# The side sum of three probability tiles by DMA instead of VectorE, and GpSimd's attention program unrolled

## The chip, the cores and the metric

The kernel runs on one core of a Trainium2 chip. The metric is the device time of one execution in microseconds (us); lower is better. Times of the parts come from one profiled execution.

## What is computed

A transformer block with modulation by `c` (adaptive layer norm), on x of 2 x 2048 x 512 in float32: attention with 16 heads of 32, then a gated feed-forward network with a Hadamard transform.

```
mod = silu(c) @ wmod                          # six vectors: sa, ca, ga, sb, cb, gb
h = layernorm(x) * (1 + ca) + sa
q, k, v = split(h @ Wqkv.T)                   # 2 batches x 16 heads, 2048 tokens, 32 wide
attn = softmax(q @ k.T / sqrt(32))            # 2048 x 2048 for each of the 32 heads
x = x + ga * ((attn @ v) @ Wproj.T + bproj)
h = layernorm(x) * (1 + cb) + sb
x = x + gb * (fwht(silu(h @ W1.T) * (h @ W3.T)) @ W2.T)
```

The change concerns the softmax's denominators: the sum of exp(score - maximum) over the 2048 keys, for each query and head.

## The kernel before

The program runs five stages one after the other: `prepare` (weights), `project_qkv`, `attend`, `project_out` and `feed_forward`. The change is in `attend`, which handles 32 heads (2 batches x 16) in turn. There is no scheduler: each engine has its own written-out program, and semaphores order the engines against each other.

For one head, keys lie in 16 tiles of 128 (`kt`, 0 to 15) on the partitions and all 2048 queries along the free dimension. TensorE makes the scores of a key tile (`score`, L811) into two halves of `pexp`; ACT exponentiates each half into `prob` (L903), a ring of 8 tiles of 128 x 2048 float32 (1 MB each, slot `kt % 8`); TensorE multiplies the tile by V (`weigh`, L820). Beside this TensorE makes the next head's scores once more, 64 pieces of 128 x 512 for the maxima alone (`maximum`, L798, into three banks of `pmax`), and VectorE reduces each piece (`maxima`, L960). The row of maxima goes through `mrow` and two small DMAs (`max_row`, L732) into the stacked q operand before the next head's first score.

The denominators are added up in two steps. First, over the key tiles, elementwise: tiles 0 to 3, 4 to 7 and 8 to 12 by GpSimd into three tiles `gsum` (`head`, L999, ten adds of 128 x 2048 per head), and tiles 13 to 15, the side sum, by VectorE into `ssum` (`side_add`, L948, eight adds of 128 x 512, put between the reductions at the places `SIDE_AT`). Then over the 128 partitions: TensorE multiplies each of the four sums by ones (`unit`, L836). These units of head g stand in the first three steps of head g + 1, in the order `UNIT_ORDER`, the side unit last, at the end of the step of tile 2. TensorE's order within a head is a table: each string of `STEPS` belongs to one key tile, M for a maximum matmul, q for a score matmul, P for `weigh`, U for a unit, T for the turning of the maxima.

```
STEPS = (["MqMqMqMqUM", "qMqqMqU", "MUqMqMqqU", "MqMqPMqMqM"] + ["PMqMqMqMqM"] * 4 + ["PMqMqMqMq"] * 6
         + ["PqqqqT", "PMqMqMqMqM"])
```

After the side unit ACT copies the sums (`sumo`, L917), SP moves them through memory (L738 to L746) and VectorE inverts them (L935); a head later GpSimd multiplies the head's context by the inverses (`divide`, L1009) and SP stores it (L753). SP also loads q, k and v of the head three further on (L721 to L724) as soon as a head's last `weigh` is done.

A slot of the ring is written again by ACT eight tiles later, after waiting for the add that read it last. Counters that start with credit (`credits`) let the first round pass.

Of the kernel before, what the change touches and what calls it, by code (L numbers as in the profile page):

```python
# [602 lines left out]
GROUPS = ((0, 1, 2, 3), (4, 5, 6, 7), (8, 9, 10, 11, 12))  # L603
ADDS = sum(len(g) - 1 for g in GROUPS)
SIDE = (13, 14, 15)
PIECES = QJ
SIDE_ADDS = (len(SIDE) - 1) * PIECES
SIDE_AT = (5, 5, 5, 6, 9, 10, 11, 13)


UNIT_ORDER = (0, 1, 2, "side")
# [21 lines left out]
def attend(nc, keep, scratch):  # L633
# [11 lines left out]
    with ExitStack() as ctx:  # L645
# [19 lines left out]
        mx = sb("mx", [P, KT])  # L665
        mrow = sb("mrow", [KT, 2, P], F32R)
        ones = sb("ones", [P, HD])
        mark = sb("mark3", [P, 11])
        pexp = ctx.enter_context(nc.psum_tensor("pexp", [P, 2, HALF], F32))
        pmax = ctx.enter_context(nc.psum_tensor("pmax", [P, MR, TOK], F32))  # L670
        pctx = ctx.enter_context(nc.psum_tensor("pctx", [P, TOK], F32))
# [12 lines left out]
        pv_done = sem("b_pv_done")  # L684
        unit_done = sem("b_unit_done")
        add_done = sem("b_add_done")
        side_done = sem("b_side_done")
        ctx_read = sem("b_ctx_read")
        sum_read = sem("b_sum_read")
# [18 lines left out]

        def exists(g):

            return not isinstance(g, int) or g < HEADS

        with nc.Block() as block:

# [73 lines left out]
            def _(pe):  # L788
# [35 lines left out]
                def unit(g, n):  # L824

                    k = UNIT_ORDER[n]
                    if n == 0:
                        pe.wait_ge(ctx_read, g + 2)
                    if k == "side":
                        pe.wait_ge(side_done, SIDE_ADDS * (g + 2))  # L830
                        src = ssum[:, :]
                    else:
                        pe.wait_ge(add_done, ADDS + ADDS * g + adds_until(GROUPS[k][-1]))
                        src = gsum[:, k, :]
                    for j in range(QJ):
                        last = pe.matmul(pctx[j * HD:(j + 1) * HD, :], ones[:, :], src[:, j * TOK:(j + 1) * TOK],  # L836
                                         start=(n == 0), stop=(n == UNITS - 1))
                    last.then_inc(unit_done, 1)
# [49 lines left out]

            @block.scalar
            def _(act):  # L890
                def exps(g, kts):
                    for kt in kts:

                        act.wait_ge(pv_done, KT * g + kt + 1)
                        old = (kt - RING) % KT
                        back = 0 if kt >= RING else 1
                        if old in SIDE:
                            act.wait_ge(side_done, SIDE_ADDS * (g + 1 - back) + PIECES * max(SIDE.index(old), 1))
                        else:
                            act.wait_ge(add_done, ADDS + ADDS * g - ADDS * back + adds_until(old))  # L900
                        for half in range(2):
                            act.wait_ge(scores, QJ * (KT * g + kt) + 2 * half + 2)
                            act.activation(prob[:, kt % RING, half * HALF:(half + 1) * HALF], pexp[:, half, :],  # L903
                                           ACT.Exp, scale=SCALE).then_inc(exp_done, 1)

                def step(g, i, r):
                    par = r % 2
                    exps(g, range(LEAD, KT))

                    act.wait_ge(out_done[par], 16 + OUTS * (2 * i + r // 2))  # L910
                    act.wait_ge(pv_done, RING + KT * (g + 1))
                    act.activation(ctxo[:, par, :], pctx[:, :], ACT.Copy).then_inc(ctx_read, 1)
                    if exists(g + 1):
                        exps(g + 1, range(LEAD))
                    act.wait_ge(unit_done, UNITS + UNITS * (g + 1))
                    act.wait_ge(sum_out, 16 + 16 * g)
                    act.activation(sumo[:, :], pctx[:, :], ACT.Copy).then_inc(sum_read, 1)  # L917

                exps(0, range(LEAD))
                heads(act, step)  # L920

            @block.vector
            def _(dve):
                dve.memset(ones[:, :], 1.0).then_inc(ones_set, 1)

                credits = ((exp_done, 2), (pv_done, RING), (unit_done, UNITS), (add_done, ADDS),
                           (side_done, SIDE_ADDS), (ctx_read, 1),
                           (sum_read, 1), (divided, 2), (sum_out, 16), (out_done[0], 16), (out_done[1], 16))
                for i, (free, n) in enumerate(credits):
                    dve.memset(mark[:, i:i + 1], 0.0).then_inc(free, n)  # L930

                def invert(g):
                    dve.wait_ge(sum_in, 16 * (g + 1))
                    dve.wait_ge(rec_out, 16 * g)
                    dve.reciprocal(recc[:, :], sumc[:, :]).then_inc(inverted, 1)  # L935

                def side_add(g, n):

                    m, piece = n // PIECES + 1, n % PIECES
                    cols = slice(piece * S // PIECES, (piece + 1) * S // PIECES)  # L940
                    if piece == 0:
                        dve.wait_ge(exp_done, 2 * KT * g + 2 * SIDE[m] + 4)
                    if n == 0:
                        dve.wait_ge(unit_done, UNITS * g + UNIT_ORDER.index("side") + 1)
                    if m > 1:
                        dve.wait_ge(side_done, SIDE_ADDS * (g + 1) + n - PIECES + 1)
                    a = prob[:, SIDE[0] % RING, cols] if m == 1 else ssum[:, cols]
                    dve.tensor_tensor(ssum[:, cols], a, prob[:, SIDE[m] % RING, cols], ALU.add).then_inc(side_done, 1)  # L948

                def maxima(g, old=None):  # L950

                    for u in range(NM):
                        if old is not None:
                            for n, at in enumerate(SIDE_AT):
                                if at == u:
                                    side_add(old, n)
                        if u == NM // 2 and old is not None:
                            invert(old)
                        dve.wait_ge(mm_max, g * NM + u + 1)
                        dve.tensor_reduce(mxp[:, u // QJ, u % QJ:u % QJ + 1], pmax[:, u % MR, :], X,  # L960
                                          ALU.max).then_inc(mx_done, 1)
                    dve.wait_ge(mx_done, (g + 1) * NM)
                    dve.tensor_reduce(mx[:, :], mxp[:, :, :], X, ALU.max).then_inc(mx_all, 1)
                    dve.wait_ge(mx_turned, g + 1)
                    dve.wait_ge(m_row, 32 * g)
                    dve.tensor_scalar(mrow[:, HI, :], pmax[0:KT, TURN_BANK, 0:P], -1.0, None, ALU.mult).then_inc(m_split, 1)
                    dve.wait_ge(m_split, 2 * g + 1)
                    dve.scalar_tensor_tensor(out=mrow[:, LO, :], in0=pmax[0:KT, TURN_BANK, 0:P], scalar=-1.0,
                                             in1=mrow[:, HI, :], op0=ALU.mult, op1=ALU.subtract).then_inc(m_split, 1)

                maxima(0)
                maxima(1)
                maxima(2, 0)
                with dve.Fori(3, HEADS) as g:
                    maxima(g, g - 2)
                for n in range(SIDE_ADDS):
                    side_add(HEADS - 2, n)
                invert(HEADS - 2)
                for n in range(SIDE_ADDS):
                    side_add(HEADS - 1, n)  # L980

                dve.wait_ge(sum_read, HEADS + 1)
                dve.wait_ge(divided, HEADS + 1)
                dve.reciprocal(recb[:, :], sumo[:, :]).then_inc(last_inverted, 1)

            @block.gpsimd
            def _(pool):
                def head(g):
                    n = 0
                    for k, grp in enumerate(GROUPS):  # L990
# [3 lines left out]
                        for m, kt in enumerate(grp[1:]):  # L994
                            pool.wait_ge(exp_done, 2 * KT * g + 2 * kt + 4)
                            a = prob[:, grp[0] % RING, :] if m == 0 else dst
                            if m:
                                pool.wait_ge(add_done, ADDS + ADDS * g + n)
                            pool.tensor_tensor(dst, a, prob[:, kt % RING, :], ALU.add).then_inc(add_done, 1)  # L999
                            n += 1  # L1000

                def divide(g, n, par):

# [6 lines left out]

                pool.memset(kst[KR:KR + 2, :, :].bitcast(F32), 1.0).then_inc(stack_ones, 1)
                head(0)
                with pool.Fori(0, HEADS // 2 - 1) as n:
                    head(2 * n + 1)
                    divide(2 * n, n, 0)
                    head(2 * n + 2)
                    divide(2 * n + 1, n, 1)
                head(HEADS - 1)
                divide(HEADS - 2, HEADS // 2 - 1, 0)
                divide(HEADS - 1, HEADS // 2 - 1, 1)  # L1020


# [627 lines left out]
```

## Time and profile before

| | us |
|---|---|
| median of 3 runs | 3666.14 (3663.75 to 3666.16) |
| the profiled execution: span | 3659.7 |
| attention stage, about | 398 to 2434 of the span |
| TensorE busy | 3380.2 (92%) |
| VectorE busy | 2250.1 (61%) |
| GpSimd busy | 1631.5 (45%) |
| ACT busy | 1501.8 (41%) |

The span reaches from the first to the last instruction of the profiled execution; the median of the runs lies 6.4 us above it. Shares are means over the whole program; in the attention stage GpSimd and VectorE are busier than these shares say, since GpSimd does nothing in the feed-forward stage. PE is TensorE, PEld its weight loads, DVE VectorE, POOL GpSimd, SPq SP's queue. A granted clock of 1.00 is 2.4 GHz, 0.50 is 1.2 GHz.

### The profile page before, as it was taken

What the parts mean: (1) busy time and instruction counts of PE and PEld (TensorE: products, weight loads), DVE (VectorE), ACT (ScalarE), POOL (GpSimd) and SP (SyncE); (2) the same over time, 40 slices, a digit from 0 to 9 for tenths busy, and PEclk for the clock granted to TensorE, in tenths of its full rate; (3) what the DMA queues carried; (4) which work ended last, traced back from release to release, by engine and by line L of the source; (5) the groups of instructions that cost most, each with busy time, mean ns of one, the idle gap of its engine ahead of it and who ended that gap; (6) DMA issues with size and microseconds to landing.
All of it is one profiled execution on the core that took longest, in us unless ns stands there. A gap on an engine that the chain in (4) does not pass through costs nothing. (4 is left out here: it accounts for less than half of the span.)

```text
span 3659.7 us, 49188 instructions
## 1 busy us (share of the span) xinstructions
PE 3380.2 (92%) x15988; PEld 2120.2 (58%) x15988; DVE 2250.1 (61%) x3415; ACT 1501.8 (41%) x1845; POOL 1631.5 (45%) x421
## 2 busy tenths in 40 slices
PE   5899799999999999999998999868799999999998
PEld 3688444444444444444444444337688888888887
DVE  5434588788888787887887888849232332232332
ACT  3333155455555554545554555544332222222221
POOL 5000087778777786877787778754000000000000
PEclk7999699899999998989998989989899999999999
DMA  6465512111111111121212120036421211211211
GB/s 218 141 196 155 126 31 50 31 44 37 47 35 43 35 38 43 30 50 31 50 30 51 30 50 10 10 112 241 142 91 59 67 44 58 67 55 44 67 58 32
DMA packets 123677, 251.31 MB, mean 69 GB/s; under 512 B 24066, under 2 KB 41730, under 8 KB 112580
## 3 DMA queue, kind: packets, MB, share of 16 engines
q1 hardware_dynamic: 122180, 244.11, 22.6%
q0 software_dynamic: 1280, 4.20, 0.3%
q8 instruction: 150, 2.46, 0.3%
q14 instruction: 67, 0.55, 0.0%
HBM read 167.51 MB, written 80.21 MB: 68 GB/s over the span
## 5 line engine op out<-in xcount | busy, mean ns | idle before, releaser
L960 DVE TENSOR_REDUCE mxp<-pmax 128x1 f32<-128x512 f32 x2048 | 1281.2, 681 | 309.9 <-PE pmax L798 306.0
L903 ACT ACTIVATE prob<-pexp 128x1024 f32<-128x1024 f32 x1024 | 1006.9, 1023 | 785.6 <-PE pexp L811 780.6
L999 POOL TENSOR_TENSOR gsum<-gsum,prob 128x2048 f32<-128x2048 f32 x224 | 1031.3, 4604 | 124.8 <-ACT prob L903 109.6
L798 PE MATMUL pmax<-kst,qst 96*128 96x512 f32 x2048 | 918.5, 455 | 93.8 <-DVE mxp L960 59.5
L811 PE MATMUL pexp<-qst,kst 98*128 98x512 f32 x2048 | 820.1, 417 | 0.5 <-ACT prob L903 0.5
L798 PEld LDWEIGHTS pmax<-kst,qst 96*128 96x128 f32 x2048 | 410.3, 200 | 681.5 <-DVE mxp L960 469.0
L999 POOL TENSOR_TENSOR gsum<-prob 128x2048 f32<-128x2048 f32 x96 | 440.7, 4591 | 368.8 <-ACT prob L903 368.8
L820 PE MATMUL pctx<-prob,v 128*32 128x512 f32 x4096 | 549.6, 621 | 0.0
L811 PEld LDWEIGHTS pexp<-qst,kst 98*128 98x128 f32 x2048 | 405.1, 200 | 144.5 <-ACT prob L903 47.0
L1540 DVE TENSOR_TENSOR hid<-sil,pl 128x512 f32<-128x512 f32 x128 | 87.9, 687 | 639.5 <-PE pl L51 632.2
L51 PE MATMUL pg<-h2f,w 128*128 128x512 f32 x1536 | 371.6, 391 | 1.0 <-issue 1.0
L51 PE MATMUL pof<-w,gs 128*128 128x512 f32 x1536 | 370.3, 390 | 0.0
L51 PE MATMUL pl<-h2f,w 128*128 128x512 f32 x1536 | 369.1, 389 | 0.0
L51 PEld LDWEIGHTS pg<-h2f,w 128*128 128x128 f32 x1536 | 289.9, 189 | 61.8 <-issue 1.6
L51 PEld LDWEIGHTS pl<-h2f,w 128*128 128x128 f32 x1536 | 288.6, 188 | 59.9
L51 PEld LDWEIGHTS pof<-w,gs 128*128 128x128 f32 x1536 | 287.4, 188 | 59.0
L1465 ACT ACTIVATE sil<-pg 128x512 f32<-128x512 f32 x128 | 76.6, 598 | 443.6 <-PE pg L51 443.6
L1471 ACT ACTIVATE gs<-hid 128x512 fp32r<-128x512 f32 x128 | 80.9, 632 | 325.0 <-DVE hid L1540 325.0
L820 PEld LDWEIGHTS pctx<-prob,v 128*32 128x32 f32 x4096 | 88.3, 110 | 188.5 <-issue 152.3
L948 DVE TENSOR_TENSOR ssum<-prob 128x512 f32<-128x512 f32 x128 | 178.1, 1431 | 28.2 <-ACT prob L903 28.2
L51 PE MATMUL ps_qkv<-ht,wqk 128*128 128x512 f32 x768 | 183.9, 399 | 4.2 <-DVE ht L574 4.2
L948 DVE TENSOR_TENSOR ssum<-ssum,prob 128x512 f32<-128x512 f32 x128 | 181.7, 1423 | 0.0
(111 smaller groups left out, 1973.0 us busy)
## 6 DMA issues: line engine op xcount, KB each, us to landing
w<-w_scratch SPq DMA_DIRECT2D x128, 256.0 KB, 2.6
qst<-q_scratch SPq DMA_DIRECT2D x96, 256.0 KB, 4.0
kst<-k_scratch SPq DMA_DIRECT2D x96, 256.0 KB, 6.2
xin<-in_L_attn_query_dram SPq DMA_DIRECT2D x16, 1024.0 KB, 8.2
q_scratch<-obq SPq DMA_DIRECT2D x32, 512.0 KB, 5.0
k_scratch<-obq SPq DMA_DIRECT2D x32, 512.0 KB, 3.6
v_scratch<-vst SPq DMA_DIRECT2D x8, 1024.0 KB, 5.7
v<-v_scratch SPq DMA_DIRECT2D x32, 256.0 KB, 6.7
```

The source lines that it names most:

```text
L51: last = pe.matmul(out, stationary(a, c), moving(b, c), start=start and i == 0, stop=stop and i == n - 1)
L798: pe.matmul(pmax[:, u % MR, :], qst[0:KR, slot, qt * P:(qt + 1) * P], kst[0:KR, slot, kc * TOK:(kc + 1) * TOK], start=True, stop=True).the ...
L811: pe.matmul(pexp[:, half, j * TOK:(j + 1) * TOK], kst[:, slot, kt * P:(kt + 1) * P], qst[:, slot, q0:q0 + TOK], start=True, stop=True).the ...
L820: last = pe.matmul(pctx[j * HD:(j + 1) * HD, :], v[:, slot, kt, :], prob[:, kt % RING, j * TOK:(j + 1) * TOK], start=(kt == 0), stop=(kt = ...
L903: act.activation(prob[:, kt % RING, half * HALF:(half + 1) * HALF], pexp[:, half, :], ACT.Exp, scale=SCALE).then_inc(exp_done, 1)
L948: dve.tensor_tensor(ssum[:, cols], a, prob[:, SIDE[m] % RING, cols], ALU.add).then_inc(side_done, 1)
L960: dve.tensor_reduce(mxp[:, u // QJ, u % QJ:u % QJ + 1], pmax[:, u % MR, :], X, ALU.max).then_inc(mx_done, 1)
L999: pool.tensor_tensor(dst, a, prob[:, kt % RING, :], ALU.add).then_inc(add_done, 1)
L1465: act.activation(sil[:, :], pg[:, h % 2, :], ACT.Silu).then_inc(silu, 1)
L1471: act.activation(gs[:, h % 2, HI, :], hid[:, :], ACT.Copy).then_inc(g_hi, 1)
L1540: dve.tensor_tensor(hid[:, :], sil[:, :], pl[:, h % 2, :], ALU.mult).then_inc(prod, 1)
```

## The change

The copy of tile 13 into `ssum` becomes a DMA that ACT issues (`side_copy`) after the exponentials of tile 13; tiles 14 and 15 are added onto `ssum` by two accumulating DMAs that GpSimd issues after its ten adds of the head, each over the whole 128 x 2048 tile, the first after the copy has landed and the second after the first has landed. VectorE's `side_add` goes. The ring's slots of tiles 13, 14 and 15 are freed by the copy and by the two accumulations (`freed`). GpSimd's loop over pairs of heads is written out for all 32 heads, and ACT's loop over groups of four heads begins one group later, with the first group written out.

```diff
-PIECES = QJ
-SIDE_ADDS = (len(SIDE) - 1) * PIECES
-SIDE_AT = (5, 5, 5, 6, 9, 10, 11, 13)
+SIDE_ADDS = 16 * (len(SIDE) - 1)
...
                     if k == "side":
-                        pe.wait_ge(side_done, SIDE_ADDS * (g + 2))
+                        pe.wait_ge(side_done, SIDE_ADDS * (g + 1))
                         src = ssum[:, :]
...
+                def freed(g, kt):
+
+                    if kt == SIDE[0]:
+                        act.wait_ge(side_copied, 16 * (g + 1))
+                    else:
+                        act.wait_ge(side_done, SIDE_ADDS * g + 16 * SIDE.index(kt))
+
+                def side_copy(g):
+
+                    act.wait_ge(exp_done, 2 * KT * g + 2 * SIDE[0] + 4)
+                    act.wait_ge(unit_done, UNITS * g + UNIT_ORDER.index("side") + 1)
+                    act.dma_start(ssum[:, :], prob[:, SIDE[0] % RING, :]).then_inc(side_copied, 16)
+
...
+                        if kt == SIDE[0]:
+                            side_copy(g)
...
-                def side_add(g, n):
-
-                    m, piece = n // PIECES + 1, n % PIECES
...
-                    dve.tensor_tensor(ssum[:, cols], a, prob[:, SIDE[m] % RING, cols], ALU.add).then_inc(side_done, 1)
...
                     for u in range(NM):
-                        if old is not None:
-                            for n, at in enumerate(SIDE_AT):
-                                if at == u:
-                                    side_add(old, n)
...
                             pool.tensor_tensor(dst, a, prob[:, kt % RING, :], ALU.add).then_inc(add_done, 1)
                             n += 1
+                    for m, kt in enumerate(SIDE[1:]):
+                        pool.wait_ge(exp_done, 2 * KT * g + 2 * kt + 4)
+                        if m == 0:
+                            pool.wait_ge(side_copied, 16 * (g + 1))
+                        else:
+                            pool.wait_ge(side_done, SIDE_ADDS * g + 16 * m)
+                        pool.dma_start(ssum[:, :], prob[:, kt % RING, :], accum_op=ALU.add).then_inc(side_done, 16)
...
                 head(0)
-                with pool.Fori(0, HEADS // 2 - 1) as n:
-                    head(2 * n + 1)
-                    divide(2 * n, n, 0)
-                    head(2 * n + 2)
-                    divide(2 * n + 1, n, 1)
-                head(HEADS - 1)
-                divide(HEADS - 2, HEADS // 2 - 1, 0)
+                for g in range(HEADS - 1):
+                    head(g + 1)
+                    divide(g, g // 2, g % 2)
                 divide(HEADS - 1, HEADS // 2 - 1, 1)
```

How this moves the instructions is seen at two places. The first is GpSimd's program for one head; the rows name the line, the operation, the written and read tiles, and the semaphores waited for. Before, at the end of the program, where it is written out, it is this:

```order
L999 TENSOR_TENSOR gsum<-prob 128x2048 [waits b_exp_done,b_unit_done]
L999 TENSOR_TENSOR gsum<-gsum,prob 128x2048 [waits b_add_done,b_exp_done] x3
L1009 TENSOR_TENSOR ctxo<-ctxo,recb 128x512 [waits b_ctx_read,b_rec_in]
```

And after the change, for the same adds of a head and the divide behind them:

```order
L1000 TENSOR_TENSOR gsum<-prob 128x2048 [waits b_exp_done,b_unit_done]
L1000 TENSOR_TENSOR gsum<-gsum,prob 128x2048 [waits b_add_done,b_exp_done] x3
L1008 DMA ssum<-prob 128x2048 [waits b_side_copied,b_exp_done]
L1008 DMA ssum<-prob 128x2048 [waits b_side_done,b_exp_done]
L1017 TENSOR_TENSOR ctxo<-ctxo,recb 128x512 [waits b_ctx_read,b_rec_in]
L1000 TENSOR_TENSOR gsum<-prob 128x2048 [waits b_exp_done,b_unit_done]
```

The two accumulating DMAs stand behind the last add of the head and ahead of the divide; the second waits for the first, and the next head's first add stands behind both.

The second place is VectorE's maxima of head 2, the first that carried the side adds of an earlier head (head 0):

```order
-L960 TENSOR_REDUCE mxp<-pmax 128x1 x5
-L948 TENSOR_TENSOR ssum<-prob 128x512 x3
-L960 TENSOR_REDUCE mxp<-pmax 128x1
-L948 TENSOR_TENSOR ssum<-prob 128x512
-L960 TENSOR_REDUCE mxp<-pmax 128x1 x3
-L948 TENSOR_TENSOR ssum<-ssum,prob 128x512
-L960 TENSOR_REDUCE mxp<-pmax 128x1
```

After the change the reductions follow one another without a break up to the inversion in the middle of the head:

```order
L965 TENSOR_REDUCE mxp<-pmax 128x1 x32
L957 RECIPROCAL recc<-sumc 128x16
L965 TENSOR_REDUCE mxp<-pmax 128x1 x32
L968 TENSOR_REDUCE mx<-mxp 128x16
L971 TENSOR_SCALAR mrow<-pmax 16x128
```

Every side add has left VectorE's program; only the short inversion is left between the reductions.

## Rows read from the trace of the kernel before

**Rows 1.** The profile's page: the span.

```profile
span 3659.7 us, 49188 instructions
```

**Rows 2.** Attention stage: length, busy us PE, PEld, DVE, ACT, POOL, clock, DMA share, GB/s.

```profile
464.00:2427.00 1963.00, 1817.17 (x9148) 858.83 (x9144) 1591.32 (x2347) 1038.11 (x1081) 1520.23 (x351) 0.92 0.15 36
```

**Rows 3.** The `sumo` copy: duration min/median/max in ns, first and last start.

```profile
L917 ACT ACTIVATE sumo<-pctx x32: 597/597/598, 523.7 to 2427.4; 128x512 f32<-128x512 f32 x32
```

**Rows 4.** By line (busy, mean ns, idle before, releasers); then one tile's min/median/max.

```profile
L798 PE MATMUL pmax<-kst,qst 96*128 96x512 f32 x2048 | 918.5, 455 | 93.8 <-DVE mxp L960 59.5 <-DMA v<-v_scratch 17.0 <-issue 17.0
...
L999 POOL TENSOR_TENSOR gsum<-prob 128x2048 f32<-128x2048 f32 x96 | 440.7, 4591 | 368.8 <-ACT prob L903 368.8
...
L836 PE MATMUL pctx<-ssum,ones 128*32 128x512 f32 x256 | 45.5, 791 | 61.9 <-DVE ssum L948 61.9
...
L948 DVE TENSOR_TENSOR ssum<-ssum,prob x128: 673/680/5040, 512.2 to 2424.7; 128x512 f32<-128x512 f32 x128
```

**Rows 5.** TensorE in order of time, from 1250: start, us, instruction [idle before].

```profile
1250.47 0.50 PE L798 MATMUL pmax<-kst,qst 96*128 96x512 f32 x1 [1.99 <-DVE mxp L960]
...
1257.45 0.62 PE L811 MATMUL pexp<-qst,kst 98*128 98x512 f32 x2
1260.81 1.94 PE L836 MATMUL pctx<-ssum,ones 128*32 128x512 f32 x8 [2.74 <-DVE ssum L948]
```

**Rows 6.** VectorE in order of time, the same head's last side add.

```profile
1256.94 3.82 DVE L948 TENSOR_TENSOR ssum<-ssum,prob 128x512 f32<-128x512 f32 x1
```

**Rows 7.** Four stretches of 3 us, columns as in rows 2.

```profile
1249.00:1252.00 3.00, 1.53 (x10) 0.46 (x10) 3.00 (x6) 0.81 (x2) 0.00 (x0) 1.00 1.06 235
...
1261.00:1264.00 3.00, 3.00 (x11) 1.15 (x6) 1.44 (x3) 0.60 (x1) 3.00 (x1) 0.50 0.00 0
1264.00:1267.00 3.00, 3.00 (x11) 0.66 (x11) 0.89 (x2) 1.02 (x1) 1.15 (x1) 0.53 0.04 5
...
2439.00:2442.00 3.00, 0.00 (x0) 0.00 (x0) 0.00 (x0) 0.60 (x2) 0.00 (x0) 0.50 1.06 409
```

**Rows 8.** ACT in order of time: key tiles 13, 14 and 15 of the head.

```profile
1237.71 1.95 ACT L903 ACTIVATE prob<-pexp 128x1024 f32<-128x1024 f32 x2 [1.10 <-PE pexp L811]
1240.31 1.94 ACT L903 ACTIVATE prob<-pexp 128x1024 f32<-128x1024 f32 x2 [0.65 <-PE pexp L811]
1243.02 1.97 ACT L903 ACTIVATE prob<-pexp 128x1024 f32<-128x1024 f32 x2 [0.77 <-PE pexp L811]
```

**Rows 9.** SP's queue in order of time: the issues of its DMAs.

```profile
1241.61 1.19 SPq L732 DMA_DIRECT2D qst<-mrow  x2
1247.11 1.29 SPq L721 DMA_DIRECT2D qst<-q_scratch  x3
```

**Rows 10.** DMA issues of the whole run: count, KB each, median us to landing.

```profile
cin<-ctx_scratch SPq DMA_DIRECT2D x8, 1024.0 KB, 10.0
x_scratch<-x SPq DMA_DIRECT2D x8, 1024.0 KB, 5.0
...
w_scratch<-ob POOLq DMA_DIRECT2D x16, 256.0 KB, 2.5
...
qst<-mrow SPq DMA_DIRECT2D x64, 8.0 KB, 1.8
```

**Rows 11.** GpSimd in order of time: adds of two heads, and a divide.

```profile
1233.07 13.91 POOL L999 TENSOR_TENSOR gsum<-gsum,prob 128x2048 f32<-128x2048 f32 x3
...
1269.09 4.58 POOL L999 TENSOR_TENSOR gsum<-gsum,prob 128x2048 f32<-128x2048 f32 x1 [3.93 <-ACT prob L903]
...
1307.98 1.73 POOL L1009 TENSOR_TENSOR ctxo<-ctxo,recb 128x512 f32<-128x512 f32 x1
```

**Rows 12.** GpSimd's queue in the first stage: the issue of a DMA.

```profile
85.06 0.54 POOL L341 DMA_DIRECT2D w_scratch<-ob  x1 [1.28 <-DVE ob L323]
```

**Rows 13.** The last head, in order of time: GpSimd's last adds, TensorE's side unit.

```profile
2406.30 14.41 POOL L999 TENSOR_TENSOR gsum<-gsum,prob 128x2048 f32<-128x2048 f32 x3
...
2425.40 1.94 PE L836 MATMUL pctx<-ssum,ones 128*32 128x512 f32 x8 [2.70 <-DVE ssum L948]
```

More of the change, by code:

```diff
@@ L667, in attend @@
         ones = sb("ones", [P, HD])
-        mark = sb("mark3", [P, 11])
+        mark = sb("mark3", [P, 10])
         pexp = ctx.enter_context(nc.psum_tensor("pexp", [P, 2, HALF], F32))
@@ L686, in attend @@
         add_done = sem("b_add_done")
+        side_copied = sem("b_side_copied")
         side_done = sem("b_side_done")
@@ L709, in exists @@
         def exists(g):
-            return not isinstance(g, int) or g < HEADS
+            return not isinstance(g, int) or 0 <= g < HEADS
         with nc.Block() as block:
@@ L897, in exps @@
                         if old in SIDE:
-                            act.wait_ge(side_done, SIDE_ADDS * (g + 1 - back) + PIECES * max(SIDE.index(old), 1))
+                            if exists(g - back):
+                                freed(g - back, old)
                         else:
@@ L919, in _ @@
                 exps(0, range(LEAD))
-                heads(act, step)
+                for r in range(SLOTS):
+                    step(r, 0, r)
+                with act.Fori(1, HEADS // SLOTS - 1) as i:
+                    for r in range(SLOTS):
+                        step(i * SLOTS + r, i, r)
+                i = HEADS // SLOTS - 1
+                for r in range(SLOTS):
+                    step(i * SLOTS + r, i, r)
             @block.vector
@@ L926, in _ @@
                 credits = ((exp_done, 2), (pv_done, RING), (unit_done, UNITS), (add_done, ADDS),
-                           (side_done, SIDE_ADDS), (ctx_read, 1),
+                           (ctx_read, 1),
                            (sum_read, 1), (divided, 2), (sum_out, 16), (out_done[0], 16), (out_done[1], 16))
@@ L935, in invert @@
                     dve.reciprocal(recc[:, :], sumc[:, :]).then_inc(inverted, 1)
-                def side_add(g, n):
-                    m, piece = n // PIECES + 1, n % PIECES
[L940 to L947, printed above, removed]
-                    dve.tensor_tensor(ssum[:, cols], a, prob[:, SIDE[m] % RING, cols], ALU.add).then_inc(side_done, 1)
                 def maxima(g, old=None):
                     for u in range(NM):
-                        if old is not None:
-                            for n, at in enumerate(SIDE_AT):
-                                if at == u:
-                                    side_add(old, n)
                         if u == NM // 2 and old is not None:
@@ L975, in _ @@
                     maxima(g, g - 2)
-                for n in range(SIDE_ADDS):
-                    side_add(HEADS - 2, n)
                 invert(HEADS - 2)
-                for n in range(SIDE_ADDS):
-                    side_add(HEADS - 1, n)
                 dve.wait_ge(sum_read, HEADS + 1)
```

## Prediction

> **What bounds the kernel now.** I read the page first, for the span: 3659.7 us [rows 1]. The change lies in the attention stage alone, so the next view was the stage by itself: from 464 to 2427 us TensorE is busy 1817 of 1963 us at a mean granted clock of 0.92 [rows 2]. The row of the `sumo` copy, one instruction per head, gives the pitch: 32 copies from 523.7 to 2427.4 us, so (2427.4 - 523.7) / 31 = 61.4 us per head [rows 3]. TensorE is thus the bound with small holes in it, and the question is which wait makes them. In the view by lines two releasers stand out, both VectorE: 59.5 us before the maximum matmuls (L798) and 61.9 us before the side unit (L836 on `ssum`) [rows 4], together 121 / 32 = 3.8 us per head.
>
> One head shows how this comes about. TensorE stands 1.99 us before 1250.47, since VectorE is behind with the maxima, and 2.74 us before 1260.81, where the side unit waits for `ssum` [rows 5]. A side add takes 0.68 us in the median but up to 5.04 us [rows 4]; the last one of this head took 3.82 us, from 1256.94 to 1260.76 [rows 6]. In between lies a GpSimd add over two SBUF tiles. So these adds are not long, they wait for GpSimd. A third cost follows: after the stall the granted clock is 0.50 to 0.53 (the 1.2 GHz level) until about 1266.8 [rows 7], some 6 us at half speed, or 3 us lost. Everything a perfect removal could return is 3.8 + 3.0 = 6.8 us a head, a floor of 54.6 us.
>
> **The change part by part.** *Removed:* 8 side adds per head from VectorE, 256 in all. That ends the 1.99 us stall, and VectorE's share in the 2.74 us one.
>
> *Moved to ACT:* one copying DMA of 1 MB after the exponentials of key tile 13. They end at 1237.71 + 1.95 = 1239.66, and those of tile 14 begin at 1240.31 after 0.65 us idle [rows 8]. An issue on SP takes 1.29 / 3 = 0.43 us [rows 9]; on ACT I take the same, which fits into the 0.65. If that cover were gone it would cost 0.4 us a head, 13 us. The landing: 1 MB from SBUF takes 5.0 us [rows 10], so about 1245. That is before GpSimd can use it, and the ring slot that it frees (tile 5 of the next head) is wanted far later. It runs beside the `mrow` DMAs, issued from 1241.61 [rows 9], 1.8 us to landing [rows 10], whose result TensorE wants with the first score of the next head at about 1247.1. Even wholly behind the copy they land at 1245 + 1.8 = 1246.8. I price it at nothing.
>
> *Added on GpSimd:* two accumulating DMAs of 1 MB, tiles 14 and 15, behind the ten adds of the head and ahead of the divide, the second waiting for the first to land. This is the step that decides. In the head shown, the last three adds start at 1233.07 and take 13.91, so the last ends at 1246.98; both tiles have been ready since 1243.02 + 1.97 = 1245.0 at the latest [rows 8, 11]. So the two transfers start only when GpSimd gets there, one behind the other. The side unit comes after both. Its head's next pitch is therefore a sum: from the side unit to the end of GpSimd's adds, then issue, landing, issue, landing. The first piece I read from the head after the one shown: side unit at 1260.81 [rows 5], divide at 1307.98 [rows 11], 47.2 us. I take this head because it begins at the half clock after a stall, as each head would. It is the exponentials and then GpSimd's own adds that fill these 47.2 us, not VectorE; so nothing that is removed shortens it. New pitch = 47.2 + 2 issues + X1 + X2.
>
> An issue by GpSimd takes 0.54 us [rows 12], two 1.1. For X there is no row: the trace has no accumulating DMA. The nearest are the GpSimd-issued copies of 256 KB, 2.5 us to landing, and 1 MB copies from SBUF, 5.0 us [rows 10]. With a fixed part f and a part b per MB, f + b/4 = 2.5 and f + b = 5.0, so b = 3.3 and f = 1.7. Lower bound: an accumulation costs what a copy costs, X = 5.0. Upper bound: the slowest 1 MB row, 10.0 us for `cin` [rows 10], is b = 8.3; doubled, X = 18.3. An accumulation has to read two operands for each one that a copy reads, so I take twice the transfer, X2 = 1.7 + 6.7 = 8.3; this is a choice, an estimate from the two rows.
>
> X1 has company. At 1247.11 SP starts the seven loads of 256 KB for the head three further on [rows 9], and from 1249 to 1252 the DMA engines are 1.06 busy while moving only 235 GB/s [rows 7]. If the first accumulation gets every other turn, its 6.7 us become 13.3 and X1 = 15.0; if it slips into idle moments (at the same busy share 1 MB loads moved 409 GB/s at 2439 us [rows 7], so not all of that share is work) X1 = 8.3. I take the middle, 11.7. The Trainium skill has a rule on this (DMA: Bandwidth & Descriptors, "Issuing engines are not separate DMA queues"): transfers issued from ACT, SP and GpSimd run on the same 16 DMA engines and interleave. By it the estimate would be the shared one, 15.0, and the time 3994; no row here has two issuers loaded at once.
>
> Pitch: 47.2 + 1.1 + 11.7 + 8.3 = 68.3, against 61.4: +6.8 us, times 31 = +212. After the last head there are no loads: the add ends at 2406.30 + 14.41 = 2420.7 and the side unit starts at 2425.40 [rows 13], 4.7 later; then 1.1 + 8.3 + 8.3 = 17.8, so +13. In all +225 us. The profiled execution's span is 3659.7, the median of the runs 3666.1; the 6.4 us around it stay. 3666 + 225 = **3891 us**.
>
> *What is queued behind the new waits.* GpSimd stands until the first accumulation lands, about 1247 + 0.5 + 11.7 = 1259, then issues the second and divides (1.74 us) until 1262; SP waits for that divide before it stores the context, and behind the store stand the `sum` transfers, which themselves need TensorE's side unit at about 1268. Then come the adds of tiles 1 and 2, until about 1271; tile 3 of the next head, wanted after it, comes some 8 us after the side unit (now 1269.09 [rows 11] after 1260.81), so at about 1276. So GpSimd catches up in the stall that it causes, at no further cost. ACT's waits for ring slots 6 and 7 end with the accumulations, before TensorE goes on. TensorE's stall grows to 1268 - 1256 = 12 us; the clock falls as it does now, so that loss is not counted again.
>
> *The unrolled GpSimd and ACT programs:* no cost and no gain. Where a group of GpSimd's adds begins, all its idle time (368.8 of 368.8 us) is put down to ACT's exponentials [rows 4] and none to the loop.
>
> **The rivals.** *Faster.* The accumulations cost no more than copies. With X1 = X2 = 5.0 the pitch is 47.2 + 1.1 + 10.0 = 58.3, -3.2 x 31 = -98, +6 at the end: 3574. With X1 halved by the loads (8.3) the pitch is 61.6 and the time 3678. Between them, 3626. It decides at X1 + X2 = 12.9 us; below that the freed VectorE pays. For it: the 5.0 us rows are for just this size. Against: two operands, and the loads fall on the first one exactly. The Trainium skill's fit for GpSimd-issued transfers (DMA: Bandwidth & Descriptors, "Anatomy of one DMA — SWDGE (gpsimd) path"), 2.0 us plus bytes at 436 GB/s, would make it 4.4 us each. That would give about 3536, an estimate; it would say 2.6 us for 256 KB, and the row's 2.5 agrees.
>
> *Much slower.* An accumulation costs three transfers or more (read, read, write without overlap). X2 = 1.7 + 10 = 11.7; X1 between 11.7 and 20.7 (the loads hold the engines for some 9 us), middle 16.2: pitch 76.2, +457, +20 at the end, 4143. At five transfers X2 = 18.3, X1 = 22.8, pitch 89.4, 4565. For it: nothing in the trace shows a DMA doing arithmetic at the rate of a copy. Against: two reads for a write are enough to explain an addition.
>
> *No change.* X1 + X2 near 12.9, within 0.2 us, would hold the time to 7 us.
>
> **How the numbers follow.** Forecast (twice a copy, X1 from 8.3 to 15.0: 3788 to 3994) 0.55; much slower (4000 to 4600) 0.24; faster (3535 to 3655) 0.18; no change 0.03. The likeliest case gives 3891. The range 3600 to 4250 takes in the forecast, the lower part of the slow case and the upper part of the fast one, and leaves about 0.1 on either side. 0.2% is 7 us, about what can be told from no change here: faster 0.18, same 0.03, slower 0.79.
>
> **What would show it.** TensorE's idle time before L836 on `ssum` should grow from 1.9 to some 10 us a head and be released by the accumulating DMA; its idle time before L798 should lose VectorE as releaser; the first accumulation's landing should be longer than the second's; GpSimd's adds should stay at 4.6 us. I am wrong if the landings sum to under 13 us (then faster), if they are beyond 28 us, if the piece of 47.2 us changes, or if ACT, standing for the copy, holds up the scores.

## The result, and the profile after

The changed kernel takes 3840.5 us (3838.6 to 3841.5, 4 runs) against 3664.9 us for the kernel before in the same comparison: a ratio of 1.0495, 95% interval 1.0464 to 1.0527. It is slower by 176 us; 225 were forecast. The runs of the kernel before spread by up to 0.9% (3636 to 3670 us over all comparisons here), so every ratio below is taken against its own runs on the same chip.

First the page of the changed kernel (busy us and share), and from its view by lines the groups that answer to [rows 4]: busy, mean ns, idle time before and its releaser.

```profile
span 3837.9 us, 48352 instructions
...
PE 3321.6 (87%) x15988; PEld 2103.7 (55%) x15988; DVE 1913.5 (50%) x3158; ACT 1497.3 (39%) x1845; POOL 1660.7 (43%) x485
...
L797 PE MATMUL pmax<-kst,qst 96*128 96x512 f32 x2048 | 900.4, 446 | 29.9 <-DMA v<-v_scratch 17.1
...
L835 PE MATMUL pctx<-ssum,ones 128*32 128x512 f32 x256 | 61.9, 1061 | 358.8 <-DMA ssum<-prob 358.8
...
L1008 POOL DMA_DIRECT2D ssum<-prob x64 | 55.8, 871 | 360.7 <-DMA ssum<-prob 360.7
```

VectorE has all but left the list of those that TensorE waits for: before L797 (the old L798) 0.3 us of its 59.5 remain. In its place, the side unit waits for the DMA, 358.8 / 32 = 11.2 us a head instead of 1.9. GpSimd itself stands as long, 360.7 / 32 = 11.3 us a head, for the first of its two accumulations. The `sumo` copy gives the new pitch, (2603.5 - 530.6) / 31 = 66.9 us against 61.4 [rows 3]; 5.46 us times 31 heads are 169 of the 176 us.

```profile
L932 ACT ACTIVATE sumo<-pctx x32: 597/597/598, 530.6 to 2603.5; 128x512 f32<-128x512 f32 x32
```

One head in order of time, TensorE's side units first (of two heads), then GpSimd:

```profile
1344.95 1.94 PE L835 MATMUL pctx<-ssum,ones 128*32 128x512 f32 x8 [11.73 <-DMA ssum<-prob]
...
1410.78 1.93 PE L835 MATMUL pctx<-ssum,ones 128*32 128x512 f32 x8 [10.69 <-DMA ssum<-prob]
```

```profile
1377.60 14.02 POOL L1000 TENSOR_TENSOR gsum<-gsum,prob 128x2048 f32<-128x2048 f32 x3
1391.56 0.87 POOL L1008 DMA_DIRECT2D ssum<-prob  x1
1403.57 0.88 POOL L1008 DMA_DIRECT2D ssum<-prob  x1 [11.14 <-DMA ssum<-prob]
1404.14 1.59 POOL L1017 TENSOR_TENSOR ctxo<-ctxo,recb 128x512 f32<-128x512 f32 x1
1405.37 4.81 POOL L1000 TENSOR_TENSOR gsum<-prob 128x2048 f32<-128x2048 f32 x1
...
1419.07 4.58 POOL L1000 TENSOR_TENSOR gsum<-gsum,prob 128x2048 f32<-128x2048 f32 x1 [4.22 <-ACT prob L916]
```

The chain can be read off: from the side unit at 1344.95 to the first accumulation 46.6 us, from that to the second 12.0 us, from that to the next side unit 7.2 us; together 65.8. The last head has no loads beside it; there the first takes 7.5 us and the second 7.2:

```profile
2586.82 0.87 POOL L1008 DMA_DIRECT2D ssum<-prob  x1
2594.28 0.86 POOL L1008 DMA_DIRECT2D ssum<-prob  x1 [6.59 <-DMA ssum<-prob]
...
2601.51 1.93 PE L835 MATMUL pctx<-ssum,ones 128*32 128x512 f32 x8 [12.65 <-DMA ssum<-prob]
```

For TensorE the loss is the difference of two changes. Over the 31 pitches it now works 1707 of 2072 us, where it worked 1761 of 1903 before; in the lines (before, then after) the first number is the length and the second TensorE's busy time, and the granted clock stands behind POOL's:

```profile
524.00:2427.00 1903.00, 1760.65 (x8867) 831.62 (x8865) 1541.82 (x2274) 1006.22 (x1048) 1472.31 (x340) 0.92 0.15 36
```

```profile
531.00:2603.00 2072.00, 1707.34 (x8867) 818.67 (x8865) 1215.76 (x2026) 1001.69 (x1048) 1497.60 (x402) 0.90 0.33 80
```

Its idle time has grown by 222 us, from 142 to 365, and its own work has become 53 us shorter; 222 - 53 = 169.

The landings by DMA issue (median us, as in [rows 10]):

```profile
ssum<-prob POOLq DMA_DIRECT2D x64, 1024.0 KB, 7.2
ssum<-prob ACTq DMA_DIRECT2D x32, 1024.0 KB, 4.6
...
kst<-k_scratch SPq DMA_DIRECT2D x96, 256.0 KB, 10.0
```

### The profile page after: what moved, and what is told of

It reads as the page before. It is cut to its first block and busy times, and to the rows that moved or that the text cites. A ratio compares the mean times of both kernels' runs of the same rounds, so it can differ in the third digit from the quotient of the medians.

```text
span 3837.9 us, 48352 instructions
## 1 busy us (share of the span) xinstructions
PE 3321.6 (87%) x15988; PEld 2103.7 (55%) x15988; DVE 1913.5 (50%) x3158; ACT 1497.3 (39%) x1845; POOL 1660.7 (43%) x485
## 5 line engine op out<-in xcount | busy, mean ns | idle before, releaser
L797 PE MATMUL pmax<-kst,qst 96*128 96x512 f32 x2048 | 900.4, 446 | 29.9 <-DMA v<-v_scratch 17.1
L810 PE MATMUL pexp<-qst,kst 98*128 98x512 f32 x2048 | 804.6, 409 | 0.8 <-ACT prob L916 0.8
L797 PEld LDWEIGHTS pmax<-kst,qst 96*128 96x128 f32 x2048 | 403.3, 197 | 592.3 <-DVE mxp L965 370.3
L810 PEld LDWEIGHTS pexp<-qst,kst 98*128 98x128 f32 x2048 | 395.9, 196 | 137.7 <-ACT prob L916 44.1
L835 PE MATMUL pctx<-ssum,ones 128*32 128x512 f32 x256 | 61.9, 1061 | 358.8 <-DMA ssum<-prob 358.8
L1008 POOL DMA_DIRECT2D ssum<-prob x64 | 55.8, 871 | 360.7 <-DMA ssum<-prob 360.7
```

What stands on the lines that cost most here:

```text
L797: pe.matmul(pmax[:, u % MR, :], qst[0:KR, slot, qt * P:(qt + 1) * P], kst[0:KR, slot, kc * TOK:(kc + 1) * TOK], start=True, stop=True).the ...
L810: pe.matmul(pexp[:, half, j * TOK:(j + 1) * TOK], kst[:, slot, kt * P:(kt + 1) * P], qst[:, slot, q0:q0 + TOK], start=True, stop=True).the ...
L1008: pool.dma_start(ssum[:, :], prob[:, kt % RING, :], accum_op=ALU.add).then_inc(side_done, 16)
```

## The experiments

**1. The written-out program alone.** The kernel before, with GpSimd's loop written out.

```diff
-                with pool.Fori(0, HEADS // 2 - 1) as n:
-                    head(2 * n + 1)
-                    divide(2 * n, n, 0)
...
+                for g in range(HEADS - 1):
+                    head(g + 1)
+                    divide(g, g // 2, g % 2)
```

> The kernel before with GpSimd's loop over heads written out and nothing else. Main theory (the serial chain of two accumulating DMAs makes the loss, the written-out program costs nothing): 3665 us, within 7 us of before. Rival (part of the loss is the longer program and its instruction fetches): 3680 us or more.

Measured: 3671 us against 3650, ratio 1.0061 (1.0026 to 1.0096). The main theory missed: 21 us is outside its 7 us, and more than the 15 us from which the rival counted. As a share of the loss it is small, 21 of 176 us, and it is smaller than the spread of the kernel before. The rival's reason is not borne out by the page: it counts 150 instruction loads on one queue for this kernel and for the one before, and 73 against 67 on the other. The page and the view by lines show where the time lies: TensorE waits longer for VectorE, 71.3 us instead of 59.5 before the maxima and 68.8 instead of 61.9 before the side unit [rows 4]; GpSimd's own idle time at the start of a group is 369.6 against 368.8.

```profile
L798 PE MATMUL pmax<-kst,qst 96*128 96x512 f32 x2048 | 917.7, 454 | 104.7 <-DVE mxp L960 71.3
...
L999 POOL TENSOR_TENSOR gsum<-prob 128x2048 f32<-128x2048 f32 x96 | 441.2, 4596 | 369.6 <-ACT prob L903 369.6
...
L836 PE MATMUL pctx<-ssum,ones 128*32 128x512 f32 x256 | 44.7, 778 | 68.8 <-DVE ssum L948 68.8
```

That points to the moments at which VectorE's side adds meet GpSimd's adds, which the changed kernel no longer has, and not to GpSimd's program as such; the first half of this is argued, not shown, and experiment 8 tests the second. The 12 + 7 us more waiting are of the size of the 21 us between the medians, but the profiled executions are only 5 us apart, so the split stays open.

**2. Copies instead of accumulations.** The side sum then holds tile 15 alone.

```diff
-                        pool.dma_start(ssum[:, :], prob[:, kt % RING, :], accum_op=ALU.add).then_inc(side_done, 16)
+                        pool.dma_start(ssum[:, :], prob[:, kt % RING, :]).then_inc(side_done, 16)
```

> The changed kernel with the two accumulating DMAs replaced by plain copies of the same tiles from the same queue; the side sum then holds tile 15 alone. Main theory (an accumulation costs about twice a copy's transfer, and both lie on the path of the pitch): the second landing falls from 7.2 to about 4.6 us, the first from about 12.8 to about 9.5, pitch 66.9 to about 61, time about 3660 us. Rival (an accumulation costs no more than a copy; what counts is the issue by GpSimd and the fixed part): landings unchanged, 3840 us.

Measured: 3712 us, ratio 1.0175 (1.0135 to 1.0216); pitch (2473.2 - 525.1) / 31 = 62.8 us. The median landing of both together falls from 7.2 to 5.9 us; the two issues of the last head, which has no loads beside it, are 5.1 us apart instead of 7.5:

```profile
ssum<-prob POOLq DMA_DIRECT2D x64, 1024.0 KB, 5.9
```

```profile
2461.33 0.60 POOL L1008 DMA_DIRECT2D ssum<-prob  x1
2466.38 0.54 POOL L1008 DMA_DIRECT2D ssum<-prob  x1 [4.46 <-DMA ssum<-prob]
```

The direction is that of the main theory, and the rival is out. The time is 50 us longer than expected: in the mean of the 28 heads that load, a first copy takes 10.7 us to the next issue where 9.5 were expected, and over all heads the second takes 5.5 where 4.6 were expected. The first copies, too, meet the loads. So an accumulation does cost more than a copy of the same bytes, but even copies in this place lose.

**3. The loads out of the way.** SP starts the loads of the head three further on after the transfers of the sums.

```diff
-                    if not static or g + 3 < HEADS:
-
-                        sp.wait_ge(pv_done, RING + KT * g)
-                        load(g + 3, (r + 3) % SLOTS)
                     if not static or g >= 2:
                         store(g - 2, par, i * 2 + r // 2 - 1)
                     if not static or g >= 1:
                         invert(g - 1)
+                    if not static or g + 3 < HEADS:
+
+                        sp.wait_ge(pv_done, RING + KT * g)
+                        load(g + 3, (r + 3) % SLOTS)
```

> The changed kernel with SP's seven loads for the head three further on moved behind the transfers of the sums, some 15 us into the next head, away from the accumulations. Main theory (the first accumulation is long because it shares the DMA engines with these loads): the first landing falls from about 12.8 to 7.5 us in the 28 heads that load, as in the last four heads; 28 x 5.3 = 148 us less, about 3692 us. Rival (the first is long for another reason, such as the copy before it or GpSimd's own work): 3840 us; rival that the later loads are then late for TensorE: above 3840 us.

Measured: 3707 us, ratio 1.0162 (1.0131 to 1.0194); pitch (2472.8 - 525.1) / 31 = 62.8 us. GpSimd in order of time, one head:

```profile
1328.86 0.87 POOL L1008 DMA_DIRECT2D ssum<-prob  x1
1336.31 0.87 POOL L1008 DMA_DIRECT2D ssum<-prob  x1 [6.58 <-DMA ssum<-prob]
```

From the first issue to the second it is now 7.5 us in this head instead of 12.0, as in a head without loads. In the mean of the first 28 heads it falls from 12.8 to 8.2 us, so the loads make 4.6 of the 5.3 us above 7.5. The main theory's 3692 is missed by 15 us, the rivals by far more. `kst` lands in 6.1 us again instead of 10.0: the two held each other up.

The rest goes with a transfer that no run here moved. In 16 of the 32 heads a load of 16 KB of instructions falls between the two issues, and there the step takes 7.9 to 9.8 us; in the other 16 it takes 7.4 to 7.5. One of the longer ones:

```profile
760.22 0.86 POOL L1008 DMA_DIRECT2D ssum<-prob  x1
769.90 0.87 POOL L1008 DMA_DIRECT2D ssum<-prob  x1 [8.82 <-DMA ssum<-prob]
```

The kernel before makes 150 such loads too, as many as this one, so they do not come from writing the program out. That the load is the cause is not shown.

**4. No accumulation.** The side unit waits for the copy alone; tiles 14 and 15 are left out of the denominators, and their ring slots are free once TensorE has read them.

```diff
-                        pe.wait_ge(side_done, SIDE_ADDS * (g + 1))
+                        pe.wait_ge(side_copied, 16 * (g + 1))
...
-                        act.wait_ge(side_done, SIDE_ADDS * g + 16 * SIDE.index(kt))
+                        act.wait_ge(pv_done, RING + KT * g + kt + 1)
...
-                    for m, kt in enumerate(SIDE[1:]):
...
-                        pool.dma_start(ssum[:, :], prob[:, kt % RING, :], accum_op=ALU.add).then_inc(side_done, 16)
```

> The changed kernel without the two accumulating DMAs: the side unit waits for the copy alone, so tiles 14 and 15 are left out of the denominators. Main theory (the loss is the chain behind GpSimd's adds, and VectorE's side adds cost the kernel before about 6.8 us a head): pitch about 54.6, time about 3455 us. Rival (taking the adds from VectorE is worth nothing since GpSimd's ten adds or TensorE's own work bind): 3640 us or more.

Measured: 3428 us, ratio 0.9396 (0.9358 to 0.9435); pitch (2189.8 - 515.2) / 31 = 54.0 us, where 54.6 was expected. The side unit has no idle time left:

```profile
L835 PE MATMUL pctx<-ssum,ones 128*32 128x512 f32 x256 | 35.0, 619 | 0.0
```

So a head without the side adds, and with nothing in their place but the copy, is 7.4 us shorter; the two accumulations take that and 5.5 us more.

**5. The first accumulation one add earlier.** It is issued behind GpSimd's add of tile 11, the second behind that of tile 12.

```diff
+SIDE_AFTER = (11, 12)
...
                             n += 1
-                    for m, kt in enumerate(SIDE[1:]):
...
+                            if kt in SIDE_AFTER:
+                                side_add(g, SIDE_AFTER.index(kt))
```

> The changed kernel with the first accumulation issued ahead of GpSimd's last add (tile 12) instead of behind it. Main theory (the pitch is the piece up to the first accumulation plus two landings, and the first one's length is set by the loads it meets): the first starts about 3 us earlier (1388.7 instead of 1391.6 in the head at 1345 us, when the copy has landed), but the loads then fall on the end of the first and the start of the second; 2 to 3 us a head, 3750 to 3780 us. Rival (only the place in GpSimd's order counts, not the loads): an add's length and more, 4.6 us a head, 3700 us. Rival (GpSimd's stand before its last add makes the sum of tiles 8 to 12 late): 3840 us or more.

Measured: 3803 us, ratio 1.0379 (1.0339 to 1.0419). That is 37 us below the changed kernel, about half of what was expected. GpSimd and then TensorE in one head:

```profile
1374.66 0.88 POOL L1013 DMA_DIRECT2D ssum<-prob  x1 [2.29 <-DMA ssum<-prob]
1375.28 4.87 POOL L1001 TENSOR_TENSOR gsum<-gsum,prob 128x2048 f32<-128x2048 f32 x1
1384.12 0.89 POOL L1013 DMA_DIRECT2D ssum<-prob  x1 [3.97 <-DMA ssum<-prob]
```

```profile
1396.00 1.94 PE L836 MATMUL pctx<-ssum,ones 128*32 128x512 f32 x8 [10.45 <-DMA ssum<-prob]
```

The first now takes 9.5 us, the second 11.9: together 21.3 us where they were 19.2, and it starts 44.3 us after the side unit instead of 46.6. In the last four heads, which have no loads, the two take 7.5 and 7.3 us in this order too. The loads slow whichever of the two they meet, so most of the earlier start is given back. Of the theories, the main one has the direction and the mechanism, though its time was too low; the place alone (4.6 us a head) does not decide.

**6. The middle tiles.** Tiles 10, 11 and 12 become the side sum; their accumulations stand behind GpSimd's adds of tiles 9 and 13, and its third group closes the head.

```diff
-GROUPS = ((0, 1, 2, 3), (4, 5, 6, 7), (8, 9, 10, 11, 12))
+GROUPS = ((0, 1, 2, 3), (4, 5, 6, 7), (8, 9, 13, 14, 15))
...
-SIDE = (13, 14, 15)
+SIDE = (10, 11, 12)
+SIDE_AFTER = (9, 13)
...
-UNIT_ORDER = (0, 1, 2, "side")
+UNIT_ORDER = (0, 1, "side", 2)
...
```

> The changed kernel with tiles 10, 11, 12 as the side sum instead of 13, 14, 15: GpSimd adds 8, 9, 13, 14, 15 in its third group, issues the first accumulation behind its add of tile 9 and the second behind that of tile 13, and the side unit stands third, the third group's last. Main theory (what costs is that both landings stand behind GpSimd's last add; hidden behind its adds they cost nothing): the side unit waits 0 to 3 us, pitch 54 to 57, 3440 to 3530 us. Rival (GpSimd's ten adds, two issues and waits no longer fit in the shorter pitch, its sum comes late): pitch about 60, 3620 us.

Measured: 3449 us, ratio 0.9413 (0.9387 to 0.9439), pitch (2214.8 - 514.0) / 31 = 54.9 us; the landings are no shorter (median 8.1 us), but the side unit waits only 15.4 us in all 32 heads together.

**7. The middle tiles and the late loads.** Both edits together.

> The kernel with tiles 10, 11, 12 as the side sum and SP's loads moved behind the transfers of the sums as well. Main theory: both landings at 7.5 us, no wait at the side unit, the pitch that of TensorE's own work, 53 to 55, 3425 to 3460 us. Rival (GpSimd's chain binds or the loads come late): 3500 us or more.

Measured: 3414 us, ratio 0.9316 (0.9289 to 0.9342): the fastest version here, 6.8% below the kernel before. One head, GpSimd and then TensorE's units:

```profile
1298.93 0.88 POOL L1013 DMA_DIRECT2D ssum<-prob  x1 [2.11 <-ACT prob L917]
1301.61 4.58 POOL L1001 TENSOR_TENSOR gsum<-gsum,prob 128x2048 f32<-128x2048 f32 x1 [1.81 <-ACT prob L917]
1306.50 0.88 POOL L1013 DMA_DIRECT2D ssum<-prob  x1 [0.30 <-POOL gsum L1001]
1307.12 9.59 POOL L1001 TENSOR_TENSOR gsum<-gsum,prob 128x2048 f32<-128x2048 f32 x2
1316.68 1.28 POOL L1022 TENSOR_TENSOR ctxo<-ctxo,recb 128x512 f32<-128x512 f32 x1
```

```profile
1314.99 1.07 PE L836 MATMUL pctx<-ssum,ones 128*32 128x512 f32 x8
1317.58 1.06 PE L836 MATMUL pctx<-gsum,ones 128*32 128x512 f32 x8
```

The two accumulations run while GpSimd adds, and the side unit stands at its place without a wait, in this head and in 29 others; in the remaining two it waits 13.3 us in all. The time came out 11 us below the expected range; the late loads bring 35 us over experiment 6.

**8. No accumulation, GpSimd's loop as before.** Tiles 14 and 15 are left out of the denominators again, by the edits of experiment 4; GpSimd's loop over pairs of heads stands as in the kernel before.

> The kernel without the two accumulating DMAs (tiles 14 and 15 are left out of the denominators) and with GpSimd's loop over heads as before, not written out. Main theory (the written-out program costs nothing by itself; what it changed in the kernel before was when GpSimd's adds met VectorE's): the same time as with the written-out program, 3428 us within 10. Rival (the written-out program costs time itself): 3410 us or less.

Measured: 3423 us, ratio 0.9339 (0.9313 to 0.9365), against 3428 us and 0.9396 (0.9358 to 0.9435) for the written-out one. The ratios lie 0.0057 apart, nearly as far as in experiment 1, but they cannot decide: the two kernels ran on different chips, and the kernel before took 3650 us on the one and 3665 on the other. The pitches can, the written-out one (experiment 4) first:

```profile
L932 ACT ACTIVATE sumo<-pctx x32: 598/603/603, 515.2 to 2189.8; 128x512 f32<-128x512 f32 x32
```

```profile
L932 ACT ACTIVATE sumo<-pctx x32: 597/603/603, 515.9 to 2193.8; 128x512 f32<-128x512 f32 x32
```

They are 54.0 and 54.1 us. Where VectorE has no side adds, writing the program out costs nothing that can be told. The loop with the accumulating DMAs inside it was not tried, nor was ACT's loop as before, which the change also altered.

## Why the prediction was right

The forecast case came about: each step of the sum is found in the profile after, and the experiments take the loads, the additions and the accumulations away one by one.

*The piece up to the first accumulation*, forecast at 47.2 us from one head: 46.6 in the head shown, and 66.9 - 12.1 - 7.2 = 47.6 in the mean, where 12.1 is what GpSimd spends from one issue to the next (11.3 idle and 0.87 for the issue). It did not change when VectorE was freed, as argued. Each head does begin at the half clock, as was argued too: the side unit's matmuls take 1061 ns in the mean, against 791 before [rows 4], when 13 of the 32 side units ran at the half clock.

*The second accumulation*, forecast at 0.54 + 8.3 = 8.9 us: 7.2. This is the term that was mis-sized. The issue takes 0.87 us, not 0.54 [rows 12], but that lies within the landing, and the choice of twice the copy's transfer was too dear. An accumulation without company takes 7.5 us to the next issue, a copy on the same queue about 5.1 (experiment 2, the heads without loads), so with the fixed 1.7 us the transfer is (7.5 - 1.7) / (5.1 - 1.7) = 1.7 times as long.

*The first accumulation*, forecast at 0.54 + 11.7 = 12.2: 12.0 in the head shown, and 12.8 in the mean of the 28 heads that load: (32 x 12.1 - 4 x 7.5) / 28. That it lay between alone and every other turn was a choice; experiment 3 shows that the loads make most of the difference (8.2 us in the mean with the loads moved). That the forecast came so near is partly luck, for two errors met: the transfer alone was put too high (6.7 us, where 7.5 - 1.7 = 5.8 were measured), and the sharing too low. With 5.8 us, every other turn would make 1.7 + 2 x 5.8 = 13.3, an estimate, against the 12.8 measured. The Trainium skill's rule that all issuers share the same DMA engines and interleave (DMA: Bandwidth & Descriptors, "Issuing engines are not separate DMA queues") agrees with the trace in this. The price that the prediction worked out by it, 15.0, was too high with the transfer that it took.

*The copy on ACT at nothing*: right. Its issue takes 0.47 us, ACT's idle time before tile 14 hid it, and although the `mrow` DMAs take 2.8 us to land now instead of 1.8, TensorE waits for them nowhere.

*VectorE's relief*: 6.8 us a head were forecast at best, a floor of 54.6; experiment 4 gives 7.4 and 54.0, and experiment 7 goes to (2181.4 - 513.8) / 31 = 53.8. In experiment 4 TensorE's own work over the 31 pitches is 1643.8 us, where it was 1760.7 before:

```profile
515.00:2190.00 1675.00, 1643.82 (x8867) 802.15 (x8867) 1212.58 (x2026) 998.91 (x1050) 1454.35 (x341) 0.99 0.22 61
```

That is 3.8 us a head at a mean clock of 0.99 instead of 0.92; the 3.0 us for the clock were read from one head and were too few. Its idle time falls from 142 to 31 us, 3.6 a head, where 3.8 were forecast.

*What is queued behind*: as argued, GpSimd catches up in the stall that it causes. In the head shown it waits 4.22 us for ACT before the add at 1419.07.

*The end*: forecast +13, from the last add to the side unit 17.8 us; measured 2601.51 - 2586.82 = 14.7, so +10 over the 4.7 of before.

*The sum*: 6.8 us times 31 were forecast, 5.5 measured. Of the 1.4 us between them the second accumulation gives 1.7 and the longer first piece takes back 0.4. The faster rival fails at X1 + X2: 19.2 us with the issues in the head shown, not under 12.9 + 1.1 = 14.0. Even copies stay above that, with 15.5 in the mean of all heads (experiment 2). The much slower rival fails at the same number; it needed 16.2 + 11.7 + 1.1 = 29.0.

*The written-out program*, priced at nothing: so in the changed kernel's setting (experiment 8). By itself in the kernel before it cost 0.6% (experiment 1), which the prediction had not seen; since nothing of it is left where VectorE's adds are gone, it goes with them, but how is not shown.

## What to carry to other kernels

When work is moved from a compute engine to DMA queues, count from the moment its issuing engine gets to it: here two dependent transfers behind the last of ten adds cost their whole landing times, though the engine they relieved had been a real bottleneck. Give the transfers data that are ready in the middle of the period and let the adds of the issuing engine cover them; here the same two DMAs turned from 5% slower to 6.8% faster by choosing other tiles, with the order that goes with them, and moving one set of loads. And look at what else starts at that moment: loads that were not urgent made an urgent transfer 70% longer here.

## What the runs showed of the hardware

An accumulating DMA of 1 MB within SBUF took 7.2 to 7.5 us without the loads beside it, from its issue to the instruction that waits for it; a copy took 4.6 us to landing from ACT's queue and about 5.1 to the next issue on GpSimd's. Beside the accumulation SP's issues became slower too: three `kst` issues took 3.92 us instead of 1.30, and the loads landed in 10.0 us instead of 6.2, with no added TensorE wait (before `maximum` 17.1 us are put down to loads, against 17.0 before). Before, then after:

```profile
1248.50 1.30 SPq L723 DMA_DIRECT2D kst<-k_scratch  x3
...
kst<-k_scratch SPq DMA_DIRECT2D x96, 256.0 KB, 6.2
```

```profile
1392.78 3.92 SPq L722 DMA_DIRECT2D kst<-k_scratch  x3
```

In the heads shown, a stall of 11 us costs no more clock behind it than one of 3 us. After the long one the granted clock is 0.50 until about 1417, 6 us after TensorE goes on, as it was after the short one [rows 7]. Over the stage TensorE's own work even became shorter, as shown above.

```profile
1412.00:1415.00 3.00, 3.00 (x12) 1.36 (x12) 1.36 (x2) 0.84 (x2) 2.85 (x1) 0.50 0.03 8
1415.00:1418.00 3.00, 3.00 (x13) 1.07 (x5) 0.75 (x3) 0.81 (x2) 0.00 (x0) 0.66 0.03 3
```
